# Two GpSimd additions a step wait for VectorE's signals, and edge-row gathers are issued two a step

**Trace summary.** One profiled execution on the slowest core, in us unless ns is written; L12 is line 12 of the kernel. 1 busy time (PEld: TensorE's weight loads), 2 busy tenths in 40 slices (PEclk: granted clock), 3 DMA queues, 4 the chain that ended last, 5 costly groups with the idle time before them and its releaser, 6 DMA issues. The chain is left out here.

```text
span 1603.6 us, 25921 instructions
## 1 busy us (share of the span) xinstructions
PE 1131.2 (71%) x6280; PEld 825.1 (51%) x6280; DVE 1373.1 (86%) x3980; ACT 837.8 (52%) x1888; POOL 991.7 (62%) x1026
## 2 busy tenths in 40 slices
PE   0678787887888787861138778778778209999880
PEld 0566666666666565641125555556555105565550
DVE  3499999999999999998977999999999715877672
ACT  0567677777777776763104565555655202333331
POOL 1676767676767676740001677777777754777775
PEclk9988989998989998975559998999999658999996
DMA  3533434343434343422000111111111143444321
GB/s 59 164 114 134 141 132 142 132 142 131 144 131 144 127 147 119 153 68 67 2 13 21 36 41 50 46 38 54 41 47 41 33 114 106 124 128 131 115 64 35
DMA packets 80092, 147.24 MB, mean 92 GB/s; under 512 B 14342, under 2 KB 42923, under 8 KB 80038
## 3 DMA queue, kind: packets, MB, share of 16 engines
q1 hardware_dynamic: 63122, 114.70, 21.9%
q0 software_dynamic: 16304, 31.62, 7.0%
q10 hardware_dynamic: 616, 0.35, 0.1%
HBM read 77.05 MB, written 71.27 MB: 92 GB/s over the span
## 5 line engine op out<-in xcount | busy, mean ns | idle before, releaser
L583 POOL DMA_INDIRECT e_rows<-in_x_dram,e_idx x200 | 196.3, 982 | 54.9 <-issue 41.8
L622 PE MATMUL bank<-x_t,w_u1x 128*128 128x512 f32 x196 | 129.3, 746 | 104.2 <-ACT x_t L687 103.5
L435 POOL TENSOR_TENSOR n_xb<-x,beta_b 128x512 f32<-128x512 f32 x98 | 124.3, 1268 | 113.9 <-DVE n_w L426 78.4
L445 ACT ACTIVATE o_out<-n_w,n_nm,n_rs 128x128 f32<-128x128 f32 x392 | 164.9, 521 | 12.4 <-DVE n_nm L416 11.4
L1026 PE MATMUL bank<-w_rel,s_t 128*128 128x512 f32 x200 | 111.8, 665 | 56.6 <-DVE val L1093 48.7
L389 DVE SCALAR_TENSOR_TENSOR n_mid<-n_mid 128x12 f32<-128x12 f32 x104 | 140.5, 1351 | 0.2
L440 POOL TENSOR_TENSOR n_w<-n_v,gamma_b 128x512 f32<-128x512 f32 x98 | 124.7, 1273 | 25.2 <-DVE n_v L410 24.3
L630 PEld LDWEIGHTS bank<-w_self_id,x_t 128*128 128x128 f32 x784 | 123.3, 224 | 19.1 <-issue 14.6
L1210 POOL TENSOR_TENSOR ent<-ent 128x512 f32<-128x512 f32 x100 | 124.6, 1262 | 12.6 <-DVE ent L1102 10.6
L1227 POOL DMA_INDIRECT x_rows<-x_e,put_ix x100 | 113.9, 1139 | 29.1 <-issue 26.9
L630 PE MATMUL bank<-w_self_id,x_t 128*128 128x128 f32 x784 | 121.7, 307 | 0.0
(11 more groups left out here) (249 smaller groups left out, 3334.8 us busy)
## 6 DMA issues: line engine op xcount, KB each, us to landing
x_in<-in_x_dram SPq DMA_DIRECT2D x49, 512.0 KB, 4.0
x_rows<-x SPq DMA_DIRECT2D x48, 512.0 KB
out_dram<-o_out SPq DMA_DIRECT2D x48, 512.0 KB
same_g<-same_run SPq DMA_DIRECT2D x25, 256.0 KB, 3.6
reached_rows<-x_e SPq DMA_DIRECT2D x25, 256.0 KB, 2.4
more_h<-more_of_run SPq DMA_DIRECT2D x25, 256.0 KB
rcnt_h<-inverse_count SPq DMA_DIRECT2D x25, 256.0 KB
xl_r<-reached_rows SPq DMA_DIRECT2D x25, 256.0 KB
```

The source lines that it names most:

```text
L435: pool.tensor_tensor(B["xb"][:, g.slot % 2], x1_rows, along(beta_b), ALU.add).then_inc(t_xb, 1)
L445: ins = act.activation(out_rows[:, j, :], B["w"][:, g.slot, j, :], ACT.Identity, bias=B["nm"][:, g.slot % 2, j:j + 1], scale=B["rs"][:, sl ...
L583: pool.indirect_dma_start(e_rows[:, j, :], None, x[:, :], bass.IndirectOffsetOnAxis(ap=e_idx[:, j:j + 1], axis=0)).then_inc(e_got[half], 16)
L622: pe.matmul(pU[:, :], w_u1x[:, :], x1_t[:, g.slot % 2, :], start=True, stop=True).then_inc(c_U, 1)
```

**Timings so far.**

| | us |
|---|---|
| executions | 1598.96, 1600.88, 1605.73 |
| span of the profiled execution, first to last instruction | 1603.6 |
| VectorE busy in the span | 1373.1 (86%) |
| GpSimd busy | 991.7 (62%) |
| ScalarE busy | 837.8 (52%) |
| VectorE busy from 400 to 600 us | 196.77 of 200 |
| GpSimd busy from 400 to 600 us | 137.32 of 200 |

**Computes.**

```python
x = _layernorm(x + _L0_gnn_ref(x, ...))            # relational attention over edges, softmax over relations
x = _layernorm(x + _L1_gnn_ref(x, edge_attr, ...)) # message MLP, segment mean, update MLP, its own norm:
#   upd = relu([x, agg] @ uW1 + ub1) @ uW2 + ub2 + x
#   (upd - mu) * rsqrt(var + eps) * gamma + beta
```

**Change tried.** L440 (gamma) waits for the variances of the same step as well (b_mv), and L435 (residual) for the scaling of the group before it rather than of the one two before it. Their order within a step is swapped. The eight gathers of a turn are spread over all four steps, two a step, one behind each of the two tensor instructions; the second half's last two move into the turn that uses them. TensorE's transposes and ScalarE's copies of the edge rows move from steps 1 and 2 to steps 0 and 2.

```diff
--- before.py
+++ after.py
@@ -431,12 +431,13 @@
             return v[:, :].unsqueeze(1).broadcast_to([P, QUAD, F])
 
         def tail_residual(pool, g, B, x1_rows):
-            need(pool, t_y, g.n - 1)
+            need(pool, t_y, g.n)
             pool.tensor_tensor(B["xb"][:, g.slot % 2], x1_rows, along(beta_b), ALU.add).then_inc(t_xb, 1)
 
         def tail_gamma(pool, g, B):
             need(pool, t_out, g.n - 3)
             pool.wait_ge(t_v, g.n + 1)
+            pool.wait_ge(b_mv, g.n + ADD)
             pool.tensor_tensor(B["w"][:, g.slot], B["v"][:, g.slot % 2], along(gamma_b), ALU.mult).then_inc(t_w, 1)
 
         def tail_out(act, g, slot, B, out_rows):
@@ -578,29 +579,36 @@
                                          (idx_src, idx_dst)[half][:, bass.ds(e * QUAD, QUAD)]).then_inc(e_ix, 1)
                         pool.wait_ge(e_ix, 2 * e + half + 1)
 
-                    def gather(half):
-                        for j in range(4 * half, 4 * half + 4):
-                            pool.indirect_dma_start(e_rows[:, j, :], None, x[:, :],
-                                                    bass.IndirectOffsetOnAxis(ap=e_idx[:, j:j + 1], axis=0)).then_inc(e_got[half], 16)
+                    def gather(half, j):
+                        r = 4 * half + j
+                        pool.indirect_dma_start(e_rows[:, r, :], None, x[:, :],
+                                                bass.IndirectOffsetOnAxis(ap=e_idx[:, r:r + 1], axis=0)).then_inc(e_got[half], 16)
 
                     pool.memset(B["st"][:, :, :, :, :], 0.0).then_inc(c_zero, 1)
 
-                    for half in range(2):
-                        indices(0, half)
-                        gather(half)
+                    indices(0, 0)
+                    for j in range(QUAD):
+                        gather(0, j)
+                    indices(0, 1)
+                    gather(1, 0)
+                    gather(1, 1)
 
                     def step(turn, k):
-                        ahead = has_edges(turn + 1) and k >= 2
+                        e = turn if k == 0 else turn + 1
+                        half, j, fresh = ((1, 2, False), (0, 0, True), (0, 2, False), (1, 0, True))[k]
+                        ahead = has_edges(e)
+                        g = at(turn, k, ADD)
+                        if ahead and fresh:
+                            indices(e, half)
+                        if g.real:
+                            tail_gamma(pool, g, B)
                         if ahead:
-                            indices(turn + 1, k - 2)
-                        g = at(turn, k, ADD)
+                            gather(half, j)
                         if g.real:
                             pool.wait_ge(c_x1, g.n + 1)
                             tail_residual(pool, g, B, rows_of(x1, g))
                         if ahead:
-                            gather(k - 2)
-                        if g.real:
-                            tail_gamma(pool, g, B)
+                            gather(half, j + 1)
                     steps(pool, step)
 
                 @block.tensor
@@ -645,12 +653,13 @@
                             for j in range(QUAD):
                                 ins = pe.transpose(pX[:, j * P:(j + 1) * P], rows_of(x1, g)[:, j, :], ident[:, :])
                             ins.then_inc(c_X, 1)
-                        if has_edges(turn) and k in (1, 2):
-                            pe.wait_ge(e_got[k - 1], 64 * (turn + 1))
-                            need(pe, e_ts, 2 * turn + k - 1)
-                            need(pe, e_kept, 2 * turn + k - 1)
-                            for j in range(QUAD):
-                                ins = pe.transpose(pE[:, j * P:(j + 1) * P], e_rows[:, QUAD * (k - 1) + j, :], ident[:, :])
+                        if has_edges(turn) and k in (0, 2):
+                            half = k // 2
+                            pe.wait_ge(e_got[half], 64 * (turn + 1))
+                            need(pe, e_ts, 2 * turn + half)
+                            need(pe, e_kept, 2 * turn + half)
+                            for j in range(QUAD):
+                                ins = pe.transpose(pE[:, j * P:(j + 1) * P], e_rows[:, QUAD * half + j, :], ident[:, :])
                             ins.then_inc(e_T, 1)
                         if has_edges(turn) and k == 3:
                             pe.wait_ge(e_ts, 2 * turn + 2)
@@ -695,8 +704,8 @@
                                 ins = act.activation(rows_of(x1, g)[:, j, :], pS[g.slot % 2][:, j * F:(j + 1) * F], ACT.Copy,
                                                      scale=B["rs"][:, slot, NORM1, j:j + 1])
                             ins.then_inc(c_x1, 1)
-                        if has_edges(turn) and k in (1, 2):
-                            c = k - 1
+                        if has_edges(turn) and k in (0, 2):
+                            c = k // 2
                             act.wait_ge(e_T, 2 * turn + c + 1)
                             need(act, e_L, turn)
                             act.copy(e_t[:, c, :], pE[:, :]).then_inc(e_ts, 1)
```

**Forecast.** GpSimd was to bound the node stage: 2.54 + 2.52 = 5.06 us, about 0.2 for index copies, 5.5 with slack; (6.67 - 5.5) x 98 steps is 115 us less, so 1486 us, range 1450 to 1535.

**Effect.** Change in run time: -8.6%.

The changed kernel takes 1464.66 us (median; 1461.49 to 1465.57) where the one before took 1602.04 us beside it: a ratio of 0.9141, interval 0.9122 to 0.9159, or 137 us less. The forecast was 1486 us in a range of 1450 to 1535.

The account below looks back on a forecast made before the run.

Parts of the forecast that it names:

- The diagnosis: Node stage, L389: the variance multiplication's mean of 1434 ns is mostly waiting, since undisturbed it takes 0.15 us.
- The rule: Node stage: an SBUF-only VectorE instruction is held while a GpSimd tensor instruction runs; no size of its own.
- The size removed: Node stage, each step: the 1.28 us hold at L389 vanishes, with neighbouring ones 1.5 to 1.8 us, all on the path.
- The new bound: Node stage: GpSimd, strictly ordered, sets the step at 5.3 us, taken as 5.5 us with some slack lost.
- Splitting the gathers removes the pile-ups: Node stage, GpSimd: splitting costs nothing by itself and removes the bursts of four that pile the additions up.
- The strongest way to the other side: Node stage: additions hit scaling and next first additions, gathers join the loop; 6.8 us a step, 1614 us; slower 0.04.

**Why the prediction was right.**

The main cause of the 137 us is that GpSimd's tensor instructions hardly overlap VectorE instructions that read two operands from SBUF any more: what these lost to holds fell from 1.83 to 0.21 us a step. The prediction named these holds and said that they would vanish, though by a rule that was too wide; four kernels with a part of the change taken back bear out the cause. GpSimd has two tensor instructions a step, gamma (a multiplication) and the residual (an addition), and its gathers fetch edge rows; each of the two got a wait for a signal of VectorE, and the gathers were spread out. Below, "held" is worked out from the mean durations at 100 to 500 us, less those of an unheld instruction (150 ns at L389 and L394, 170 at L383, 168 at L384, and 342 for each of the four scalings L426).

| kernel | time us | step us | held at L383, L384, L394 | held at L389 | held at L426 | step less holds |
|---|---|---|---|---|---|---|
| before | 1602 | 6.67 | 0.50 | 1.28 | 0.05 | 4.83 |
| changed, neither wait | 1587 | 6.47 | 0.05 | 0.92 | 0.74 | 4.76 |
| changed, gamma's wait alone | 1581 | 6.41 | 0.00 | 0.00 | 1.70 | 4.71 |
| changed, waits but gathers in fours | 1545 | 6.16 | 0.86 | 0.24 | 0.03 | 5.03 |
| changed, residual's wait alone | 1536 | 5.96 | 0.08 | 0.87 | 0.14 | 4.87 |
| changed | 1465 | 5.21 | 0.02 | 0.01 | 0.18 | 5.00 |

The steps differ by 1.46 us, and less their holds by 0.32 at most. The holds are most of the difference. The step with gathers in fours is that of an execution of 1553 us, 8 us above the median. Left out is an addition for the edges that also reads SBUF twice, once in four steps: it was held for 0.25 us before and 0.31 us after the change, under 0.08 us a step.

**The diagnosis held.** The prediction read the 1434 ns of a multiplication of 128x12 elements at L389 as waiting and not as work, since an undisturbed one took 0.15 us and the longest ended with the last of three GpSimd instructions. After the change the mean was 164 ns.

**The rule was too wide, and luck covered that.** The prediction said that a VectorE instruction that reads only SBUF is held while a GpSimd tensor instruction runs, and that both would be safe beside statistics, since most of these read PSUM. Only 4 of the 12 statistics in a step do; the others read one operand, from SBUF, and by that rule they would have been held in their turn. They were not: between 100 and 500 us of the changed kernel, 305 of the 308 statistics of the scaled rows lay wholly inside a GpSimd tensor instruction, and none took over 280 ns. Their group before and after, with count, busy us and mean ns:

```profile
L376 DVE BATCH_NORM_STATS2 n_st<-n_w 128x6 f32<-128x128 f32 x240 | 51.2, 275 | 0.0
L376 DVE BATCH_NORM_STATS2 n_st<-n_w 128x6 f32<-128x128 f32 x308 | 65.5, 272 | 0.0
```

Held were instructions with two operands in SBUF, so the places were right, but not for the reason given.

The diagnosis, with the rule so narrowed, agrees with the Trainium skill, "SBUF — State Buffer", section "Who interferes with whom": a VectorE instruction with two SBUF inputs contends with a GpSimd instruction that reads SBUF, and one with at most one SBUF input outside the two-port modes does not. In these traces L410, which reads PSUM and SBUF, never took over 0.70 us in any of the kernels, and the reciprocal and statistics kept their durations beside gamma, while L389 and L426 were held.

**The size removed was right, and what it removed was on the path.** 1.5 to 1.8 us a step were forecast to vanish; holds fell from 1.83 to 0.21 us, by 1.62 us. Of that 1.46 us reached the step, times 97 is 141.5 us, the whole difference of the spans.

**The new bound was mis-sized.** The prediction had GpSimd set a step of 5.3 us, and 5.5 with lost slack, which makes 115 us in all; the step is 5.21. Two terms were off. A gather was charged 0.28 us of issue, taken from gathers that follow one another; one that follows a tensor instruction shows 0.16, so GpSimd needs about 2 x 1.28 + 2 x (0.99 + 0.16) + 0.2 = 5.1 us. And GpSimd isn't the only limit: with one gather a step less its queue waited for VectorE in nearly every step, but the step fell only to 5.09 us, while holds fell from 0.21 to 0.04 us, which is as much. With ScalarE's output cut to a quarter the step did not fall. The changed kernel is near several limits at once (VectorE busy 389 of 400 us, ScalarE 378, GpSimd 355, and late input rows); which of them sets the last 0.2 us stays open.

**"Splitting the gathers removes the pile-ups" was right, and incomplete.** The prediction didn't see how much the two parts need each other. The even gathers without the waits gave 14 us, the waits with gathers in fours 55 us, both together 137. Bursts make GpSimd late, and a late instruction runs at once whatever it was to wait for (L384 took 3.07 us in such a place). Without the waits GpSimd is early and starts on L389 or L426. Each wait guards only its own place: with gamma's alone the scaling was held 1.70 us a step, with the residual's alone L389 was held 0.87.

**The strongest way to the other side did not come.** It had the tensor instructions hit the scaling instead, at 6.8 us a step. That does happen when only gamma waits (6.41 us a step), and the residual's wait is what prevents it.

**The clock is no rival.** The mean granted TensorE clock at 100 to 500 us rose from 0.90 of full speed (2.4 GHz) to 1.00. But with neither wait it was 0.99, and the kernel still took 1587 us. Before the change TensorE sat idle for up to 4.4 us in the longest holds, and two matmuls that followed such a wait took 1.82 us where others took 1.12; but VectorE's idle time before the instructions that read TensorE's results, its additions and a third of its statistics, was 0.0 us between 100 and 500 us.

**What to carry to other kernels.**

A tiny instruction with a mean ten times its own length may be held: look in the timeline for the GpSimd instruction that ends with it. When GpSimd must read SBUF beside a full VectorE, give it a place, beside VectorE's work on PSUM or with one SBUF input, by waiting on the signal that opens that place, and do so for every such instruction: here one wait of two gave 20 to 65 us of 137. Then keep GpSimd's other work even, so that it comes to the place in time; a wait can delay an instruction and never bring it forward.

**What was not expected of the hardware.**

The hold began before the GpSimd instruction's record did. With gamma's wait alone, the last scaling of a step (306.24) should have ended at 306.58, 0.17 us before the residual's record (306.75), and was held to 308.20. With the residual's wait alone, an L389 at 303.55 should have ended at 303.70, 0.49 us before gamma's record (304.19), and ended at 305.51. In both, a gather was running on GpSimd and the tensor instruction behind it had its signals already. Where the signal was still missing, a gather held nothing: in a step of the changed kernel, scalings beside one took their ordinary 1.13 us. All 62 held scalings of the first kernel and all 31 held L389 of the second between 100 and 500 us began like this, and so did the 4.37 us hold of the kernel before: from 303.81, unheld, it would have ended at 303.96, and the first gamma's record begins at 304.44. So in these runs a wait did more than delay the start: while its signal was missing, the instruction behind a gather held nothing. Whether the hold is early or the record late wasn't separated.
